# Splitting the second experts' first matrix between the first experts and the second attention, instead of inside the sampled attention

### What does this kernel compute?

```python
    x = x + _L0_xattn_ref(ctx_1024, ctx_1024, _layernorm(x), ...)       # dense attention, 1024 x 6404, D = 128
    x = x + _L0_ffn_ref(_layernorm(x), ...)                             # 8 experts, top 2, 320 slots each
    x = x + _L1_xattn_ref(ctx_1024, ctx_1024, _layernorm(x), mask, ...) # sampled attention, 16 heads x 5 points
    x = x + _L1_ffn_ref(_layernorm(x), ...)                             # 8 experts, top 2, by blocks of rows
...
        for e in range(W1.shape[0]):          # _L1_ffn_ref, W1 is (8, 128, 512)
            h = jax.nn.silu(xt @ W1[e] + b1[e]) * (xt @ W2[e] + b2[e])
            y = y + (h @ W3[e] + b3[e]) * cw[:, e:e + 1]
```

### What does the change do?

ScalarE makes the eight high parts right behind the last results of the first experts, before the square root of the next layer norm. GpSimd makes the eight low parts right behind the last of its sends, all in a row, and none in the sampled attention. The tiles `bsplit` and `w1s` change places in memory.

```diff
@@ -251,8 +251,8 @@
             wo4 = sn("wo4", [P, H // SEG, D])
+            bsplit = sn("bsplit", [P, 2 * F + D], F32R)
             w1s = sn("w1s", [P, E, F], F32R)
-            bsplit = sn("bsplit", [P, 2 * F + D], F32R)
@@ -628,6 +628,8 @@
             send_rows()
             for e in range(E):
                 send_results(e)
+            for e in range(E):
+                low_weights(e)
             pool.tensor_tensor(la("boff"), la("boff"), la("point"), ALU.add).then_inc(s_bias0, 1)
@@ -644,7 +646,6 @@
                     pool.wait_ge(s_aseg, u + 1)
-                    low_weights(u)
                     for v in range(2):
@@ -655,8 +656,6 @@
                 split_biases()
-                for e in range(E):
-                    low_weights(e)
@@ -788,6 +787,9 @@
             results(E - 2)
             results(E - 1)
+            act.wait_ge(in_w1[0], 16)
+            for e in range(E):
+                act.copy(w1s[:, e, :], w1_1[:, e, :]).then_inc(s_wh, 1)
 
             layernorm(2)
@@ -828,9 +830,6 @@
                 act.activation(wo4[:, m, :], la("woT"), ACT.Identity, scale=la("half_rows")[:, m:m + 1]).then_inc(s_wo4, 1)
-            act.wait_ge(in_w1[0], 16)
-            for e in range(E):
-                act.copy(w1s[:, e, :], w1_1[:, e, :]).then_inc(s_wh, 1)
             distances(0, range(SW))
```

### What does the profiler show before the change?

The page is one execution under the profiler, slowest core; times in us unless marked ns, Lnnn a source line. Parts: engine busy times, 40 slices in busy tenths (PEclk is TensorE's granted clock), DMA queues, the critical chain, the costliest instruction groups (busy, mean ns, idle before and its releaser), DMA issues.

```text
span 632.5 us, 11166 instructions
## 1 busy us (share of the span) xinstructions
PE 421.3 (67%) x3838; PEld 340.9 (54%) x3838; DVE 448.6 (71%) x865; ACT 301.1 (48%) x637; POOL 349.3 (55%) x246
## 2 busy tenths in 40 slices
PE   5768999999999950089504123767765501999990
PEld 3436888877688640079503022656654401888880
DVE  3797999978999858069635569999996670555552
ACT  3705655576677625056406385667212521455540
POOL 3696776787699805506721278887791064132231
PEclk9987999999999955589857555555555555999995
DMA  8915500000000120160165520111110012200003
GB/s 334 290 62 166 127 2 1 1 2 1 1 1 2 45 90 28 51 209 19 35 226 126 27 47 15 30 31 41 31 37 9 3 34 68 70 16 17 20 12 100
DMA packets 55802, 38.33 MB, mean 61 GB/s; under 512 B 24759, under 2 KB 46737, under 8 KB 55358
## 3 DMA queue, kind: packets, MB, share of 16 engines
q1 hardware_dynamic: 53070, 32.90, 18.9%
q0 software_dynamic: 2528, 3.95, 2.0%
q10 hardware_dynamic: 144, 0.72, 0.3%
HBM read 28.16 MB, written 10.51 MB: 61 GB/s over the span
## 4 chain that ended last, share of the span: by engine, by line
PE 47%; DVE 26%; POOL 9%; issue 8%; DMA 5%; ACT 4%; SPq 1%; POOLq 0%; DVEq 0%; ACTq 0%
PE ps L1597 10%; PE ps L1598 10%; PE ps L1599 9%; DVE att L1362 4%; DVE mx L989 4%; POOL steps L654 4%; PE ps L1780 3%; DVE ps L1374 3%; PE ps L1626 2%; POOL block_rows L537 2%; PE ps L1758 2%; POOL chosen_rows L525 2%; PE ps L1767 2%; PE ps L1580 1%; DVE steps L1399 1%
## 5 line engine op out<-in xcount | busy, mean ns | idle before, releaser
L626 POOL TENSOR_TENSOR pTl<-pT,pTh 128x512 fp32r<-128x512 f32 (+1 forms) x102 | 130.7, 1295 | 38.4 <-ACT pTh L745 22.4
L744 ACT ACTIVATE pT<-ps 128x512 f32<-128x512 f32 (+1 forms) x102 | 61.2, 600 | 59.1 <-DVE ps L1049 56.0
L654 POOL TENSOR_TENSOR steps<-hat,aseg 128x2080 f32<-128x2080 f32 x15 | 68.8, 4606 | 2.3 <-DVE att L1362 2.3
L1061 DVE TENSOR_TENSOR ps<-ps,pT 128x512 f32<-128x512 f32 x100 | 69.0, 690 | 0.4
L989 DVE TENSOR_REDUCE mx<-ps 128x1 f32<-128x512 f32 (+2 forms) x64 | 60.6, 970 | 10.7 <-PE ps L1626 10.7
L745 ACT ACTIVATE pTh<-ps 128x512 fp32r<-128x512 f32 (+1 forms) x102 | 61.1, 599 | 0.0
L544 POOL DMA_INDIRECT block_results<-yrow,xg x23 | 22.4, 974 | 68.3 <-DVE yrow L1225 65.5
L1049 DVE TENSOR_TENSOR ps<-ps,nmB 128x512 f32<-128x512 f32 x76 | 52.8, 695 | 9.7 <-PE ps L1599 6.4
L1597 PE MATMUL ps<-pTl,ctxNh 128*128 128x512 f32 (+1 forms) x102 | 40.8, 400 | 2.5 <-POOL pTl L626 2.5
L1597 PE MATMUL ps<-qTl,ctxTh 128*128 128x512 f32 (+1 forms) x102 | 41.5, 407 | 0.7 <-ACT pTh L745 0.7
L575 POOL DMA_INDIRECT expert_rows<-yrow,xg x24 | 24.9, 1037 | 30.0 <-DVE yrow L1239 21.6
(11 more groups left out here) (283 smaller groups left out, 1182.1 us busy)
## 6 DMA issues: line engine op xcount, KB each, us to landing
w<-in_w SPq DMA_DIRECT2D x3, 2048.0 KB, 9.4
vwin<-window_values SPq DMA_DIRECT2D x128, 26.0 KB
ctxT<-in_ctxT SPq DMA_DIRECT2D x3, 1024.0 KB, 9.5
block_rows<-blank SPq DMA_DIRECT2D x1, 1495.0 KB, 14.3
chosen_rows<-blank SPq DMA_DIRECT2D x1, 1440.0 KB, 6.5
xg<-chosen_rows SPq DMA_DIRECT2D x8, 144.0 KB, 2.2
expert_rows<-blank SPq DMA_DIRECT2D x1, 1024.0 KB, 9.5
ypair<-expert_rows SPq DMA_DIRECT2D x1, 1024.0 KB, 4.9
```

Source lines behind the costliest of these rows:

```text
L626: pool.tensor_tensor(pTl[0:n, j % NPB, :], pT[0:n, j % NPB, :], pTh[0:n, j % NPB, :].bitcast(F32), ALU.subtract).then_inc(s_pl, 1)
L654: pool.tensor_tensor(*weighted(g), ALU.mult).then_inc(s_hw, 1)
L744: act.activation(pT[0:n, j % NPB, :], ps[0:n, j % 3, :], ACT.Exp).then_inc(s_p, 1)
L1061: dve.tensor_tensor(ps[0:n, 4 + h, :], ps[0:n, 4 + h, :], pT[0:n, j % NPB, :], ALU.add).then_inc(s_sum, 1)
```

### How long did it take before?

| what | value |
| --- | --- |
| time, median of 3 runs | 635.18 us (634.38 to 636.25) |
| time of the profiled execution | 634.66 us |
| span of the profile | 632.5 us |
| busy: PE, DVE, ACT, POOL | 421.3, 448.6, 301.1, 349.3 us |
| instructions in the span | 11166 |
| low parts of W1 on POOL (L569) | 8, of 1.27 us each |
| high parts of W1 on ACT (L833) | 8, of 0.61 us each, started from 341.2 to 344.8 us |

### Faster or slower?

The kernel needs nearly the same time, 0.37% more.

| | before | after |
| --- | --- | --- |
| time, median of 11 runs | 634.92 us | 637.06 us |
| ratio, with its 95% interval | | 1.0037 (1.0023 to 1.0052) |
| span of the profiled execution | 632.5 us | 636.2 us |
| DVE busy, POOL busy | 448.6, 349.3 us | 451.0, 349.7 us |

The changed kernel is 0.37% slower, 2.1 us by the medians. VectorE's busy time has grown by 2.4 us with the same number of instructions, so some of them last longer, and the timeline shows which.

The account below looks back on a forecast made before the run. VectorE was taken to set the pace in the sampled attention. A pause loss of 3.1 to 4.0 us less 1.27 us at the end gave +1.8 to +2.7 us; the lower end gave 637.0 us, range 634.8 to 638.6.

Parts of the forecast that it names:

- a sum of +1.8 to +2.7 us: Whole kernel: +3.1 to +4.0 us in the pause less 1.27 us at the attention's end.
- The other course that the prediction named: In the pause: VectorE passes GpSimd, its additions are not held, only the 1.27 us gain is left, giving 633.9 us.
- Nothing to gain inside the attention: Sampled attention: VectorE sets the pace, so 1.27 us out of each GpSimd pair mostly becomes GpSimd idle time.
- 1.27 us off at the end: End of the sampled attention: without the low part ahead of both last products, about 1.27 us comes off.
- 3.1 to 4.0 us lost in the pause: Between last send and sampled attention: GpSimd's low parts delay VectorE's four additions, lengthening the path by 3.1 to 4.0 us.
- its two ways: In the pause: GpSimd alternates with the additions, about 3.1 us, or VectorE is held until GpSimd is done, 4.0 us.
- The sends are not delayed, and ScalarE's copies are free: In the pause: sends run ahead of the low parts; ScalarE's eight copies swap idle stretches and cost nothing.
- Later transfers would meet less traffic: Later DMAs may meet less traffic; no size given, the reason for staying at the sum's lower end.

### Why was the prediction right in its direction and size, and where it missed?

The forecast was 637.0 us within 634.8 to 638.6; the changed kernel took 637.06 us, where the kernel before took 634.92. The change is +0.37%, with an interval of 0.23% to 0.52%; the prediction had given nearly equal chances to a change within 0.3% (0.46) and to more than that (0.45). That the forecast is within 0.1 us is partly luck: it stood at the lower end of a sum of +1.8 to +2.7 us for a reason that was worth 0.07 us, and it left out a part worth 0.78 us in the two profiles, whose terms add up to 3.05 us where the medians differ by 2.14.

**The main cause.** The change costs time because its eight low parts (subtractions on 128 x 512 elements of W1), back to back on GpSimd in the pause between the first experts and the sampled attention, are still running when VectorE has to add the experts' results to the residual, an addition with both operands in SBUF. VectorE is held for the rest of the row: the first addition lasted 4.28 us instead of 0.69, on the path of everything that follows. With one operand of each of the four additions in PSUM, where ScalarE had copied the residual beforehand, and the low parts left where the change had put them, the additions lasted 0.68 to 0.70 us beside the same low parts and the kernel took 634.03 us, against 635.52 for the kernel before in the same series, ratio 0.9979 (0.9964 to 0.9994). The other course that the prediction named, additions that are not held at all, did not come: it would have given 633.9 us.

The Trainium skill, page "SBUF — State Buffer", section "Who interferes with whom", states that a VectorE instruction with two SBUF inputs contends with a GpSimd instruction that reads SBUF, and one with at most one SBUF input outside the two-port modes does not. The 4.28 us with two SBUF inputs and the 0.70 us with one agree with it.

**Nothing to gain inside the attention: right.** The prediction said that VectorE paces the attention and that GpSimd's saved time becomes idle time. From the first use of `xb`, the positions loaded back, to VectorE's product of the last batch it took 118.71 us before and 118.66 after, and GpSimd's waits for VectorE in the eight pairs rose from 18.5 to 26.9 us.

**1.27 us off at the end: right, 1.23 measured.** The prediction took the low part in front of the last two products off the end. VectorE's own product there (2080 elements, two SBUF operands) is held by GpSimd's product beside it. It fell from 6.68 to 5.45 us, because GpSimd had no low part ahead of its product and got through sooner. With only ScalarE's high parts moved it stayed at 6.68; with four low parts in the pause and four in the first pairs it fell to 5.47, and that kernel had the gain alone, ratio 0.9978 (0.9961 to 0.9995).

**3.1 to 4.0 us lost in the pause: right, 3.62 measured; of its two ways, the second.** The prediction weighed two courses: GpSimd and VectorE take turns (3.1 us), or VectorE is held until GpSimd is done (4.0 us). It was held until the low parts were done. The 4.0 was a little high, since the row ended 3.73 us after the addition began, and the held addition ended 0.55 us after that where a free one takes 0.69.

The Trainium skill, page "SBUF — State Buffer", section "SBUF: two separate sides", says that whichever of the two engines starts first "gets the pair for the whole instruction" and the other fully blocks; the pair is the SBUF ports that they share. The trace agrees for the two long products, of which VectorE's ended 2.17 and 2.19 us after GpSimd's. In the pause it shows more: the addition was due at 326.74, while low parts started every 1.22 us, and it did not get in at any of the three boundaries between low parts that followed (about 326.8, 328.0 and 329.2 us, counted from the start of the row at 320.68). Turn-taking came only when GpSimd had to wait for each low part's completion before the next: then the four additions took 0.85 to 1.63 us each, the first 1.13, and the path grew by 2.50 us to the start of `xn` (8.44 against 5.94 us from the first addition), where the prediction had 3.1 for taking turns.

**The sends are not delayed, and ScalarE's copies are free: right.** From the start of the send at 308.68 us before, 309.59 after, to that of the last one it took 10.15 us in both profiles. With the high parts moved alone the ratio was 0.9998 (0.9982 to 1.0014).

**Later transfers would meet less traffic: worth next to nothing.** This was the reason for staying at the lower end of the sum. In the stretch with the positions' way to the table and back, from the first of them to the first use of `xb`, it took 14.81 us before and 14.74 after: 0.07 us.

**Not foreseen: TensorE's clock in the projection behind the norm.** The four matmuls of 128 x 512 that make the queries each took 592 to 1075 ns before, at a granted clock of 0.69 over their stretch, a mixture of the two levels, and 1061 to 1076 ns after, at 0.50, the lower level of 1.2 GHz throughout. Together they took 3.64 us instead of 2.71, before and after:

```profile
334.23 2.71 PE L1853 MATMUL ps<-lnT,late 128*128 128x512 f32 x4
```

```profile
338.76 3.64 PE L1852 MATMUL ps<-lnT,late 128*128 128x512 f32 x4
```

These 0.93 us, less 0.14 us that the stretch behind them was shorter, are the +0.78 us between the start of `xn` and the positions. Here are the two stretches (columns: window, its length, then busy time and count of PE, PEld, DVE, ACT and POOL, the granted clock, DMA share, GB/s), before and then after:

```profile
334.20:336.90 2.70, 2.70 (x6) 0.95 (x5) 0.00 (x0) 1.27 (x2) 1.78 (x1) 0.69 1.06 291
```

```profile
338.70:342.40 3.70, 3.70 (x8) 1.57 (x7) 0.00 (x0) 1.27 (x2) 1.82 (x1) 0.50 0.15 35
```

TensorE had stood idle 21.6 us ahead of this stage before, and 25.2 us after; in both, eight matmuls of 128 x 128 came between the idle time and these four. Whether the longer idle time is the reason is open: with a wait behind each low part it had been idle for 24.1 us, and the four took 2.53 us at a clock of 0.73. In the three other kernels, with 21.5 to 21.6 us of idle time, they took 2.75 to 2.80 us, so only the changed kernel's profile shows the loss. The sum of the terms without the clock, 3.62 less 1.23 or 2.4 us, and with it, 3.1 us, both lie within the measured interval of 1.5 to 3.3 us (0.23% to 0.52% of 634.92), so the runs don't tell whether the clock part comes back in every execution.

### What carries over to other kernels?

Idle time of GpSimd is not free space: before work is moved into it, look at what VectorE does in that stretch, and whether it reads two operands from SBUF on the path. In this kernel a single long GpSimd operation, and a row of eight without waits for completion, held such an operation to their end, and the trace books this as busy time of VectorE, so compare the length of one operation with its length elsewhere. Two ways out were measured here, each 0.2% faster than the kernel before, most of it the 1.2 us won at the end of the attention: put in only as many operations as end before VectorE's data arrive, or give VectorE one operand in PSUM, with a copy made by ScalarE while it was idle.

### What did the runs show of the hardware that was not expected?

- A row of eight GpSimd operations of 1.26 us, one started every 1.22 us, kept VectorE's two-operand addition out across three boundaries; with a wait for completion behind each, the addition got in at the next boundary. What makes the difference is open: at the end of the row, the next GpSimd operation had its start in the trace at 330.44 us, without a visible gap, and yet lasted 0.79 us instead of 0.37 and ended after the addition did.
- TensorE's clock over the same four matmuls was granted at 0.69, 0.50 and 0.73 in three kernels that had left TensorE idle for 21.6, 25.2 and 24.1 us ahead of that stage, so the idle time alone does not put them in order.
